# Rewriting the attention tail of a token-to-token and mixture kernel: score layout, copied value rows, normalisation and weight loads

**Trace summary.** How to read it: one execution, slowest core, us unless ns; L and a number is a source line. 1 busy time by engine, 2 the same in 40 slices (tenths; PEclk the granted TensorE clock), 3 DMA queues, 4 the chain that set the end, 5 groups by cost and what they waited for, 6 DMA issues and landing times.

```text
span 1219.9 us, 24361 instructions
## 1 busy us (share of the span) xinstructions
PE 1059.3 (87%) x8180; PEld 839.5 (69%) x8180; DVE 801.5 (66%) x3795; ACT 568.4 (47%) x1465; POOL 481.3 (39%) x483
## 2 busy tenths in 40 slices
PE   4899999999985999999995548899999999898875
PEld 3467777777664665777774337788888888887864
DVE  2366766666664894344435217899998989898962
ACT  1145444454333887333223444565566556655422
POOL 1133444244423776444343212343434344444432
PEclk9789999999986999999996867899999999999987
DMA  5322222230000000000001100000000000000000
GB/s 141 109 90 72 70 75 71 73 87 16 1 1 1 1 1 1 2 1 1 1 1 32 47 3 1 4 4 3 5 3 5 3 5 3 5 3 7 4 6 6
DMA packets 21327, 29.44 MB, mean 24 GB/s; under 512 B 3647, under 2 KB 20672, under 8 KB 21250
## 3 DMA queue, kind: packets, MB, share of 16 engines
q1 hardware_dynamic: 18818, 26.51, 7.3%
q10 hardware_dynamic: 2432, 1.92, 0.6%
HBM read 26.01 MB, written 1.82 MB: 23 GB/s over the span
## 4 chain that ended last, share of the span: by engine, by line
PE 40%; DVE 27%; issue 11%; POOL 7%; ACT 6%; SPq 4%; DMA 4%; ACTq 1%; DVEq 0%; POOLq 0%
PE psum L1629 9%; DVE work L1040 7%; PE psum L1533 5%; DVE late L1372 4%; PE psum L1529 3%; DMA late<-in_x 3%; PE psum L1807 3%; POOL late L586 3%; DVE late L1360 2%; DVE late L1292 2%; PE psum L1694 2%; PE psum L1708 2%; ACT late L642 2%; SPq L420 2%; PE psum L1559 2%
## 5 line engine op out<-in xcount | busy, mean ns | idle before, releaser
L586 POOL TENSOR_TENSOR late<-late,kmask 96x648 f32<-96x648 f32 x88 | 116.5, 1335 | 157.2 <-ACT late L867 156.9
L1040 DVE SCALAR_TENSOR_TENSOR work<-psum,rstd,work 126x256 f32<-126x256 f32 x256 | 109.0, 479 | 89.3 <-PE psum L1533 89.3
L1533 PE MATMUL psum<-work,late 128*126 128x256 f32 x512 | 133.8, 406 | 0.0
L1629 PE MATMUL psum<-a_wcat,work 64*121 64x257 f32 x576 | 131.8, 380 | 0.2 <-POOL work L466 0.2
L1629 PE MATMUL psum<-swapped,work 64*121 64x257 f32 x576 | 131.8, 380 | 0.0
L1533 PEld LDWEIGHTS psum<-work,late 128*126 128x126 f32 x512 | 95.5, 197 | 35.1 <-issue 22.9
L1629 PEld LDWEIGHTS psum<-a_wcat,work 64*121 64x121 f32 x576 | 101.4, 180 | 11.8 <-issue 1.8
L1629 PEld LDWEIGHTS psum<-swapped,work 64*121 64x121 f32 x576 | 101.4, 180 | 7.7
L718 ACT ACTIVATE work<-work 126x512 f32<-126x512 f32 x64 | 40.6, 634 | 140.4 <-DVE work L1040 140.4
L1807 PE MATMUL psum<-late 96*108 96x216 f32 x528 | 105.1, 348 | 0.0
L485 POOL TENSOR_TENSOR y_mem<-work 126x512 f32<-126x512 f32 x32 | 40.6, 1270 | 152.6 <-DVE work L1073 152.6
(11 more groups left out here) (229 smaller groups left out, 2617.6 us busy)
## 6 DMA issues: line engine op xcount, KB each, us to landing
late<-in_x SPq DMA_DIRECT2D x30, 346.5 KB
late<-in_x SPq DMA_DIRECT2D x30, 220.5 KB
late<-in_x SPq DMA_DIRECT2D x30, 110.2 KB
out<-late SPq DMA_DIRECT2D x22, 81.0 KB
work<-in_wqkv SPq DMA_DIRECT2D x2, 436.5 KB
late<-in_x ACTq DMA_DIRECT2D x2, 346.5 KB
y_mem<-in_a_w SPq DMA_DIRECT2D x1, 480.0 KB
y_mem<-in_pw SPq DMA_DIRECT2D x1, 480.0 KB
```

What stands on the lines that cost most here:

```text
L586: nc.gpsimd.tensor_tensor(fr.kx[:, half, :].rearrange("p (i h t) -> p i h t", i=GI, h=6), keys.broadcast_to([HALF, GI, 6, T3]), kept.broad ...
L1040: last = nc.vector.scalar_tensor_tensor(out=z1[p % 2][0:NT1, 2 * c + i, 0:NW], in0=psum[0:NT1, 2 * i + h, at:at + NW], scalar=rstd1[b % 2] ...
L1533: last = nc.tensor.matmul(dst(i, c), x[:, i, NT1 * c:NT1 * c + NT1], wa[:, :], start=False, stop=True, skip_group_check=True)
L1629: last = nc.tensor.matmul(psum[0:T2, 2 * h + i, 0:MEAN], planes[u % 2][rows, h, at:at + T2], weights[rows, kk, 0:MEAN], start=(n == 0), st ...
```

**Old kernel.**

| what | value |
|---|---|
| median of 3 runs | 1216.66 us (1216.23 to 1219.38) |
| the profiled execution's own time | 1221.7 us |
| span of its profile | 1219.9 us |
| PE busy | 1059.3 us, 87% |
| DVE busy | 801.5 us, 66% |
| ACT busy | 568.4 us, 47% |
| POOL busy | 481.3 us, 39% |
| DVE busy, 800 to 1160 us | 327.93 of 360 us |
| PE busy, 800 to 1160 us | 327.30 of 360 us, granted clock 1.00 |
| ACT and POOL busy, 800 to 1160 us | 202.71 and 157.25 of 360 us |

**Computes.**

```python
def _forward(x, a1, a2, proj_w, proj_b):
    ...                                    # two performers: t is (B, 121, 64)
    t = _unfold(t, 3, 2, 1)
    return t @ proj_w + proj_b             # (64, 36, 192)

def _L0_attn_ref(x, qkv_w, qkv_b, proj_w, proj_b, temperature):
    ...
    qkv = (x @ qkv_w.T + qkv_b).reshape(B, N, 3, NUM_HEADS, HEAD_DIM)
    ...
    scores = jnp.einsum('bhnd,bhmd->bhnm', q, k) * scale
    thresh = jax.lax.top_k(scores, k_keep)[0][..., -1:]      # keep 18 of 36
    scores = jnp.where(scores >= thresh, scores, -jnp.inf)
    probs = jax.nn.softmax(scores, axis=-1)
    out = jnp.einsum('bhnm,bhmd->bhnd', probs, v)
    ...
    return out @ proj_w.T + proj_b

def _L0_ffn_ref(x, W_qkv, b_qkv, W_gate, b_gate, A, B_lora, W_proj, b_proj):
    ...                                    # router: top 2 of 8 rank-16 experts
    qkv = qkv_base + sparse_out.reshape(b, s, 3 * d)
    ...
    attn = jax.nn.softmax(jnp.einsum('bhqd,bhkd->bhqk', q, k) * scale, axis=-1)
    ...
    return out @ W_proj.T + b_proj

h = _L0_tok_ref(x, ...)
h = h + _L0_attn_ref(_layernorm(h, axis=-1), ...)
h = h + _L0_ffn_ref(_layernorm(h, axis=-1), ...)
```

**Modification.**

- Scores: the heads are split by 32-row groups. GpSimd makes two masked copies of the keys instead of six (the mask is the old one summed over row groups), and each of the 6 matmuls of a score becomes 3 matmuls on 32 rows each, with 72 columns instead of 216, into three banks.
- Values: TensorE's copies by the 0/1 matrix are gone. SyncE issues nine SBUF-to-SBUF transfers of 36 rows x 192 floats for each attention and group, and GpSimd masks all three images in one operation. ScalarE and VectorE lose their masking.
- Normalising: VectorE's subtract-and-multiply becomes one ScalarE operation for each attention, with the scale and bias made by GpSimd (two more one-column operations).
- The division by the row sum of the first attention moves from VectorE to GpSimd.
- The gather of the next group is by group rather than by pair of groups, into two tiles.
- The tail's weights are loaded to a place that nothing else uses, after the first performer's MLP instead of after the second performer; one load is gone.
- The order of the pieces in the period of every engine is new. The first attention's outputs and the second attention's scores come a period later than before.

```diff
-            old_input = carver(work, 2 * 2 * MAP1 + i * 1536)
-            wqkv.append(old_input(HALF + 1, 2, 3 * D))
-            wproj.append(old_input(PAIR, TRI // 2, D))
+            wqkv.append(tail_tile(HALF + 1, 2, 3 * D))
+            wproj.append(tail_tile(PAIR, TRI // 2, D))
...
+        def spread_values(sp, fr, g):
+
+            n = nth(*g)
+            sp.wait_ge(fr.sems["vt"], n + 1)
+            if not (isinstance(n, int) and n == 0):
+                sp.wait_ge(fr.sems["vx"], n)
+            for i in range(GI):
+                for c in range(GI):
+                    sp.dma_start(fr.vraw[T3 * c:T3 * c + T3, i, :], fr.vt[T3 * i:T3 * i + T3, :]
+                                 ).then_inc(fr.sems["v3"], 16)
+
+        def sp_tail(sp):
+            def period(j, par, live):
+                g = [before(j, par, back) for back in range(DEPTH)]
+                if live(4):
+                    spread_values(sp, fronts[1], g[4])
+                if live(1):
+                    spread_values(sp, fronts[0], g[1])
+                if live(4):
+                    store_group(sp, g[4])
...
-            sp.wait_ge(*k2("y", UNITS2))
+            sp.wait_ge(m["w2"], two.m0)
             sp.dma_start(pw, a["pw"]).then_inc(t_in, 16)
...
-            sp.dma_start(thrice, a["thrice"]).then_inc(t_in, 16)
...
             def r(fr, g):
-                c = nth(*g) + 1
-                pool.wait_ge(fr.sems["veps"], c)
+                n = nth(*g)
+                pool.wait_ge(fr.sems["mv"], n + 1)
+                nc.gpsimd.tensor_tensor(fr.nm, fr.mv[:, 0:1], minus_one[0:GT, :], ALU.mult).then_inc(fr.sems["r"], 1)
+                pool.wait_ge(fr.sems["veps"], n + 1)
                 nc.gpsimd.tensor_tensor(fr.r, fr.veps, neg_half[0:GT, 0:1], ALU.pow).then_inc(fr.sems["r"], 1)
+                pool.wait_ge(fr.sems["r"], n * 3 + 2)
+                nc.gpsimd.tensor_tensor(fr.nmr, fr.nm, fr.r, ALU.mult).then_inc(fr.sems["r"], 1)
...
+            def masked_values(fr, g):
+                n = nth(*g)
+                pool.wait_ge(fr.sems["v3"], n * (16 * GI * GI) + 16 * GI * GI)
+                if not peeled(g[0]):
+                    pool.wait_ge(backs[fr.att].sems["o"], n - 1)
+                nc.gpsimd.tensor_tensor(fr.vx[g[1]], fr.vraw, vmask[:, :].unsqueeze(1).broadcast_to([GT, GI, D]), ALU.mult
+                                        ).then_inc(fr.sems["vx"], 1)
...
             def period(j, par, live):            # GpSimd
+                if live(4):
+                    kx(fronts[1], g[4])
+                if live(2):
+                    minus_max(backs[0], g[2])
+                if live(1):
+                    kx(fronts[0], g[1])
+                if live(4):
+                    masked_values(fronts[1], g[4])
                 if live(3):
                     r(fronts[1], g[3])
                 if live(4):
                     minus_max(backs[1], g[4])
                 if live(1):
-                    kx(fronts[0], g[1], 0)
-                    kx(fronts[0], g[1], 1)
+                    masked_values(fronts[0], g[1])
                 if live(4):
                     over_sum(backs[1], g[4])
                 if live(2):
-                    minus_max(backs[0], g[2])
-                if live(3):
-                    kx(fronts[1], g[3], 0)
+                    over_sum(backs[0], g[2])
                 if live(0):
                     r(fronts[0], g[0])
-                if live(3):
-                    kx(fronts[1], g[3], 1)
...
+            def normed(fr, g):                   # ScalarE
+                n = nth(*g)
+                act.wait_ge(fr.sems["r"], n * 3 + 3)
+                if not (isinstance(n, int) and n == 0):
+                    act.wait_ge(fr.sems["tr"], n)
+                nc.scalar.activation(fr.hn, h_in if fr.att == 0 else fr.h[g[1]], ACT.Identity, scale=fr.r, bias=fr.nmr
+                                     ).then_inc(fr.sems["hn"], 1)
...
-            def normed(fr, g):                   # VectorE
-                dve.wait_ge(fr.sems["r"], nth(*g) + 1)
-                nc.vector.tensor_scalar(fr.hn, h_of(fr, g), fr.mv[:, 0:1], fr.r, ALU.subtract, ALU.mult
-                                        ).then_inc(fr.sems["hn"], 1)
...
-            def spread_values(fr, g):            # VectorE
-                ...
-            def over_sum(g):                     # VectorE
-                ...
-            def values_thrice(fr, g):            # TensorE
-                ...
+            def score(fr, g, free):              # TensorE
                 pe.wait_ge(fr.sems["vt"], nth(*g) + 1)
+                if free:
+                    pe.wait_ge(fronts[1 - fr.att].sems["scores"], nth(*free) + 1)
                 for half in range(2):
                     pe.wait_ge(fr.sems["kx"], nth(*g) * 2 + half + 1)
                     for i in range(GI):
-                        last = nc.tensor.matmul(psum[0:GT, fr.narrow, 216 * half:216 * half + 216],
-                                                fr.qx[:, half, GT * i:GT * i + GT], fr.kx[:, half, 216 * i:216 * i + 216],
-                                                start=(i == 0), stop=(i == GI - 1))
+                        for r in range(3):
+                            rows = slice(32 * r, 32 * r + 32)
+                            last = nc.tensor.matmul(psum[0:GT, fr.first + r, 2 * T3 * half:2 * T3 * half + 2 * T3],
+                                                    fr.qx[rows, half, GT * i:GT * i + GT],
+                                                    fr.kx[rows, half, 2 * T3 * i:2 * T3 * i + 2 * T3],
+                                                    start=(i == 0), stop=(i == GI - 1), skip_group_check=True)
                 last.then_inc(fr.sems["s"], 1)
```

More of the change, by code:

```diff
@@ L108, in build @@
         scratch = sb("scratch", [P, 1])
+        minus_one = sb("minus_one", [P, 1])
         const_in = sem("const_in")
@@ L268, in build @@
         blocks_set = sem("blocks_set")
-        g_tile = late_tile(P, NTAP, 2 * GT)
+        g_tile = [late_tile(P, NTAP, GT) for _ in range(2)]
+        kmask2 = late_tile(HALF, 2)
         h_in = late_tile(GT, D)
@@ L391, in load_pair, with store_group @@
             eng.dma_start(slot[:, 2, 0:T1], a["x"][2 * p:2 * p + 2, 0:EMB, S1:XCOLS]).then_inc(to, 16)
-        def store_group(sp, j, par):
+        def store_group(sp, g):
+            j, par = g
             sp.wait_ge(res_ready[par], j + 1)
-            sp.dma_start(out[bass.ds(nth(j, par) * GT, GT), :], res[par]).then_inc(res_out[par], 16)
+            rows = out.rearrange("(j n i t) d -> j i n t d", n=GI, i=2, t=T3)[bass.ds(j, 1), par, :, :, :]
+            sp.dma_start(rows.rearrange("o n t d -> (o n) t d"), res[par]).then_inc(res_out[par], 16)
+        def spread_values(sp, fr, g):
[16 more added lines that the diff above has]
+                    store_group(sp, g[4])
+            periods(sp, NG, DEPTH, period, unrolled=True)
         @block.sync
@@ L425, in _ @@
             sp.dma_start(vmask, a["vmask"]).then_inc(t_in, 16)
-            sp.dma_start(thrice, a["thrice"]).then_inc(t_in, 16)
-            with sp.Fori(0, NG // 2) as j:
-                for par in range(2):
-                    store_group(sp, j, par)
+            sp_tail(sp)
             for par in range(2):
@@ L612, in period @@
                 if live(2):
-                    minus_max(backs[0], g[2])
-                if live(3):
-                    kx(fronts[1], g[3], 0)
+                    over_sum(backs[0], g[2])
                 if live(0):
                     r(fronts[0], g[0])
-                if live(3):
-                    kx(fronts[1], g[3], 1)
             periods(pool, NG, DEPTH, period)
[L624 to L631, removed]
-        def gather_g(copy, it, i):
[L635 to L638, removed]
+        def gather_g(copy, it, i):
+            src = y2_all[EMB * i:EMB * i + EMB, bass.ds(it * GI, GI), :].rearrange("p n (r c) -> p n r c", c=PAD2)
+            x = g_tile[i].rearrange("p k (n r c) -> p k n r c", c=S3, n=GI)
+            end = 2 * S3 - 1
+            return [lambda kk=kk, upper=upper, kh=kh, kw=kw: copy(
+                x[EMB * upper:EMB * upper + EMB, kk, :, :, :], src[:, :, kh:kh + end:2, kw:kw + end:2])
+                for kk, taps in enumerate(TAPS) for upper, (kh, kw) in enumerate(taps)]
         def act_copy(dst, src):
@@ L837, in _, with gather @@
             act_mlp(act, two)
-            act.wait_ge(clipped, 3)
+            act.wait_ge(clipped, 4)
             act.wait_ge(blocks_set, 1)
             act.wait_ge(m["out"], two.m0 + two.mlp_units)
-            def gather(j, i):
-                last = gather_g(act_copy, j, i)
-                if i == 1:
-                    last.then_inc(t["g"], 1)
+            def gather(g, first, count, wait):
+                if wait:
+                    act.wait_ge(t["hp"], nth(*g) - 1)
+                copies = gather_g(act_copy, g[0], g[1])
+                for piece in copies[first:first + count]:
```

(71 more changed lines are left out.)

98 lines of the change are left out of this document (36 added, 62 removed).

**Estimate beforehand.** With VectorE and TensorE both relieved, the loop through nine value transfers was estimated at 18 to 19 us, taken as 18.1 us a period. Saving 56 us over 22 groups plus a 16.1 us wait, 72 us, gave 1145 us, range 1095 to 1190.

**After the run.** New time over old: 1.135, so slower.

The changed kernel takes 1381.93 us (median of 4 runs, 1379.19 to 1383.13) against 1217.47 us before (4 runs): the ratio is 1.135, with a 95% interval of 1.132 to 1.137. It is slower by about 164 us.

A forecast was written before the change was run, and what follows sets the result against it.

The forecast's parts named there:

- the early loads: Ahead of the tail's first gather: loading the tail's weights early ends the wait of 16.1 us there.
- 15.9 us of work a period: VectorE in the tail: loses normalising, division and one masking, 2.9 us a period, which leaves 15.9 us.
- lose the value copies: TensorE in the tail: 0.98 us less for each attention, about 2 us a period, leaving 16.8 us.
- perhaps to run the scores faster: TensorE's scores: columns stay the same in sum; if 32-row groups overlap, they cost less than before.
- The circle by the nine transfers: Tail loop: nine value transfers, then GpSimd starts the second attention's normalising, then router to next values; 18 to 19 us.
- the strongest way to a slower kernel: The transfer loop: with a landing of 6.30 us, a period of about 22.5 us and about 1241 us in all.
- 18 to 19 us: Estimated length of the tail's loop through the nine transfers and the router; 18.1 us a period was taken.
- 3.8 us for nine issues: Term of the transfer loop: nine value transfers at 0.42 us an issue take 3.8 us.
- 2 to 3 us for a landing: Term of the transfer loop: the landing that follows the nine issues, put at 2 to 3 us.
- its case of a slower kernel: The transfer loop with a landing of 6.30 us, as the last weight's: about 22.5 us a period, about 1241 us.
- the sum: Whole kernel: 22 groups times 2.55 us is 56 us, plus the ended wait of 16.1 us: 72 us less.

**Why the prediction was wrong.**

The prediction was 1145 us, in the range 1095 to 1190 us; the kernel takes 1381.93 us.

The main cause of the measured outcome is that the new value transfers stand in a circle of waits, through the written order of GpSimd: its masking waits for the transfers, and the pieces that others wait for stand behind the masking. This circle, with the waits that it and TensorE's new order leave, drops TensorE's clock to half for much of each period. A period of the tail went from 20.65 to 28.5 us. The two causes were parted by four times:

| | waits of TensorE as they are | waits filled with useless matmuls |
|---|---|---|
| GpSimd's order as changed | 1381.93 us, clock 0.72 | 1317.07 us, clock 0.97 |
| both maskings late, behind GpSimd's other pieces | 1276.1 us, clock 0.79 | 1211.71 us, clock 1.00 |

(Clock: mean from 800 to 1100 us.) The transfers in front of GpSimd's other pieces cost 106 us at the lower clock and 105 us near the full one; the clock costs 65 and 64 us. Together they are 170 us, which brings the kernel to 1211.71 us, against 1220.88 us of the kernel before beside it. With the transfers left out altogether it took 1278.76 us, no less than with all of them behind GpSimd's other pieces. With the early loads the tail starts 19 us earlier than before, so even at 1211.71 us it is no shorter in itself: 523 us from its first gather to the end, against 514 us before.

Point by point:

- The early loads were forecast to end a wait of 16.1 us. Right: the tail's first gather began at 686.92 instead of 706.09 us.
- VectorE was forecast to drop to 15.9 us of work a period. Right in size: with the maskings late and the waits filled, 235.66 us in 300 us at a period of 20.5 us are 16.1 us. It gave no time: the chain of waits of that kernel has 1.8 us of VectorE's work in a period.
- TensorE was forecast to lose the value copies and perhaps to run the scores faster. Right: a score took 1.37 us instead of 2.35 us at the full clock.
- The circle by the nine transfers was named as the new bound and as the strongest way to a slower kernel. Right as a mechanism. Its size, 18 to 19 us, was the step that failed; it measured 28.5 us, for three reasons. First, what stands in it. The prediction spelled out 3.8 us for nine issues, at the 0.42 us of another kind of load, and 2 to 3 us for a landing, which no row gave. Measured are 8.05 us from the first issue to the last landing (an issue takes 0.71 to 0.76 us, and the ninth lands 1.95 us after its issue begins), so these terms were 1.3 to 2.3 us short; its case of a slower kernel, with a landing of 6.30 us, priced the wrong one. How the rest of the 18 to 19 us was made up it does not say. On the way to the next values it names only the router, and there the written orders also put the second attention's row sums, division, probabilities, attention and projection, 7.2 us in the turn read (1031.25 to 1038.41 us). Second, only one circle was seen. The 18 issues of both attentions are one queue, and GpSimd divides the second attention's probabilities only after the first attention's masking. With the first circle alone opened, by GpSimd's scale ahead of the second attention's masking, the kernel still took 1359.25 us. Third, TensorE's pieces were taken at the full clock. In the change as made they ran at half from about 1024 to 1041 us of a 28.5 us period: probabilities, attention and projection took 5.35 us there, and 3.74 us at clock 1.00 in the kernel with late maskings and filled waits.
- The clock was in no term of the sum. The kernel before ran its steady stretch at 1.00. The change took work from TensorE and put waits into its order (0.83 us between the scores, 2.91 us ahead of the normalised rows and 2.29 us ahead of the probabilities in the turn read), and the clock fell to half.
- That the 32-row scores themselves are too slow falls as a cause: they became shorter. But they may have a part in the clock. With the maskings late the clock fell right behind the 32-row scores; with 96-row scores in the same place it stayed at 1.00 until the next wait. That kernel took 1300.26 us; its clock fell at that wait all the same. Whether it is the 32 rows or the shorter busy time was not parted.
- What stays open: at full clock and with the transfers out of the circle a period is still 20.5 us, although VectorE has 16.1 us of work. The chain there follows TensorE's written order, in which the second attention's probabilities, attention and projection now stand close together with a ScalarE copy between each. That this order is the bound is read from the chain and was not undone by an experiment.

**What to carry to other kernels.**

When work moves to another engine in a pipeline where each engine follows a written order, write down the circle from one group's result back to the next group's input, with every piece that stands ahead on each engine, and price each by a row of the same kind: here two maskings that nobody needed for a while, placed ahead of a scale and a division that others waited for, cost 106 us. Many small copies cost by the issue here, 0.71 us or more each on one queue, and not by the bytes. And where a change takes work from TensorE or puts waits into its order, price its pieces at both levels of its clock: here that was 65 us.

**What the runs showed of the hardware that was not expected.**

- An issue of an SBUF-to-SBUF copy of 36 rows x 768 bytes held SyncE for 0.71 to 0.76 us, as long as a store of 108 rows (0.76 us); one of three times 36 rows took 1.20 us. The last copy landed 1.95 us after its issue began.
- Useless matmuls in TensorE's waits, 18 in each period, and nothing else changed, made the kernel 65 us faster as the clock rose from 0.72 to 0.97; with the maskings late, 10 of them made it 64 us faster (0.79 to 1.00).
- The granted clock fell to half behind two 32-row scores of 1.37 us with a wait of only 0.83 us between them, and did not behind two 96-row scores of 2.35 and 2.44 us in the same place (a wait of 0.81 us); one kernel each.
